# A two-layer recurrence under a dense filler: the forget gate's products last, in a bank of their own, and VectorE's long operations in smaller parts

**Profile.** The page is one execution under the profiler, slowest core; times in us unless marked ns, Lnnn a source line. Parts: engine busy times, 40 slices in busy tenths (PEclk is TensorE's granted clock), DMA queues, the critical chain, the costliest instruction groups (busy, mean ns, idle before and its releaser), DMA issues. The chain is left out here.

```text
span 1115.4 us, 54596 instructions
## 1 busy us (share of the span) xinstructions
PE 1079.2 (97%) x21946; PEld 979.4 (88%) x21946; DVE 818.1 (73%) x3458; ACT 586.4 (53%) x2147; POOL 279.3 (25%) x861
## 2 busy tenths in 40 slices
PE   6889999999999999999999998899999999999998
PEld 5889999999999999999999987688888888888877
DVE  7667877877877877777777676686666666676697
ACT  4456666566566566566565543433333333334486
POOL 3523323323333333333333320380000000000041
PEclk8759999999999999999999999999999999999999
DMA  8302120120220100000001110000000000000022
GB/s 258 103 23 59 56 63 25 56 65 23 61 60 26 57 18 29 14 23 23 9 4 27 16 15 12 1 2 2 2 2 2 2 1 2 2 3 2 4 90 82
DMA packets 54913, 36.91 MB, mean 33 GB/s; under 512 B 25560, under 2 KB 53514, under 8 KB 54668
## 3 DMA queue, kind: packets, MB, share of 16 engines
q1 hardware_dynamic: 54060, 33.12, 10.4%
q10 hardware_dynamic: 608, 0.30, 0.1%
HBM read 28.42 MB, written 4.98 MB: 30 GB/s over the span
## 5 line engine op out<-in xcount | busy, mean ns | idle before, releaser
L611 ACT ACTIVATE gel<-bank,seq 128x256 f32<-128x256 f32 x256 | 121.5, 475 | 214.7 <-PE bank L1253 211.9
L1251 PE MATMUL bank<-XHL,WE 128*128 128x256 f16 x768 | 209.9, 273 | 8.2 <-DVE XHL L842 3.4
L1251 PE MATMUL bank<-GH,WE 128*128 128x256 f16 x768 | 209.1, 272 | 2.4 <-DVE GH L868 2.0
L1253 PE MATMUL bank<-XHL,WE 128*128 128x256 f16 x768 | 209.8, 273 | 0.0
L1252 PE MATMUL bank<-XHL,WE 128*128 128x256 f16 x768 | 209.7, 273 | 0.0
L1253 PE MATMUL bank<-GH,WE 128*128 128x256 f16 x768 | 209.4, 273 | 0.0
L1252 PE MATMUL bank<-GH,WE 128*128 128x256 f16 x768 | 209.3, 273 | 0.0
L1363 PE MATMUL bank<-LH,seq 128*128 128x16 f16 x6144 | 194.4, 170 | 9.9 <-DVE LH L908 9.6
L1363 PEld LDWEIGHTS bank<-LH,seq 128*128 128x128 f16 x6144 | 171.5, 96 | 30.1 <-DVE LH L908 14.1
L428 POOL TENSOR_TENSOR RH<-rf,RH 128x32 f16<-128x32 f32 x256 | 63.7, 249 | 420.0 <-ACT RH L568 419.8
L1253 PE MATMUL bank<-seq 128*128 128x64 f16 (+2 forms) x1088 | 163.7, 208 | 0.0
(11 more groups left out here) (210 smaller groups left out, 2641.2 us busy)
## 6 DMA issues: line engine op xcount, KB each, us to landing
stage<-in_L_cond_ew SPq DMA_DIRECT2D x64, 128.0 KB, 2.1
stage<-in_L_cond_W SPq DMA_DIRECT2D x32, 256.0 KB, 3.6
XHL<-in_x SPq DMA_DIRECT2D x8, 512.0 KB, 9.0
out<-WE SPq DMA_DIRECT2D x16, 256.0 KB, 2.2
stage<-in_L_cond_sw SPq DMA_DIRECT2D x2, 1024.0 KB, 6.2
scratch<-rows SPq DMA_DIRECT2D x96, 8.0 KB, 2.1
stage<-in_L_cond_Wx SPq DMA_DIRECT2D x1, 1024.0 KB, 9.0
stage<-in_L_cond_Wh SPq DMA_DIRECT2D x1, 1024.0 KB, 11.1
```

Source lines behind the costliest of these rows:

```text
L611: nc.scalar.activation(gel[:, m % 2, :], banks[m % len(banks)][:, 0:256], ACT.Gelu_apprx_tanh, scale=scale, bias=bias).then_inc(s["a_g"], 1)
L1251: MM(out_, w(HI), x(HI), start=start, stop=False, skip_group_check=True)
L1253: return MM(out_, w(HI), x(LO), start=False, stop=stop, skip_group_check=True)
```

**Timings so far.**

| | before |
|---|---|
| time, median of 3 runs | 1118.82 us (1118.76 to 1119.28) |
| the profiled execution | 1117.36 us, span 1115.4 us |
| PE busy | 1079.2 us (97%), 21946 products |
| DVE busy | 818.1 us (73%), 3458 instructions |
| ACT busy | 586.4 us (53%), 2147 instructions |
| POOL busy | 279.3 us (25%), 861 instructions |

**Computes.**

```python
# layer 0: RNN            h = tanh(h @ Wh + x_t @ Wx + b)
# layer 1: LSTM
h_bar = xp_t + prev_h @ Wh              # 4 * 256 columns: i, f, o, g
i = sigmoid(h_bar[:, 0:H]); f = sigmoid(h_bar[:, H:2*H])
o = sigmoid(h_bar[:, 2*H:3*H]); g = tanh(h_bar[:, 3*H:4*H])
next_c = f * prev_c + i * g
next_h = o * tanh(next_c)
# layer 2: shared expert (256 -> 1024 -> 256, gelu) and 2 of 4 routed experts
# layer 3: x + a low-rank adapted pair of 256 x 256 matrices
```

**Modification.** In a step TensorE issues 8 products w_lo*h_hi of i and g, 4 products w_hi*h_hi of f, waits for the low part of h, issues 8 products of i and g with h_hi and h_lo side by side (32 columns), then 8 more of f and 8 of o. The products w_hi*h_lo of i and g go to the second half of their bank; their tangent reads the first half alone, so this small term is left out of i and g. The tangent of i and g is one instruction and that of f a second one. The forget gate has a bank with four slots of four steps, the output gate two slots of four steps in one bank. VectorE's split of the layer's output (one pair of operations per 16 steps) becomes four pairs, one per 4 steps; the addition of the shared expert becomes two halves in later steps; two subtractions per block go from VectorE to GpSimd. The filler's table and the steps of other operations are set anew.

```diff
-FIG_TILES = [2, 3, 0, 1, 6, 7]
+IG_TILES = [0, 1, 6, 7]
+F_TILES = [2, 3]
 O_TILES = [4, 5]
...
-        FIG, OB = bank[0:2], bank[2:4]
+        IG, FB, OB = bank[0:2], bank[2], bank[3]
...
             def lstm_gates(blk, u):
                 n = blk * U + u
-                act.wait_ge(s["pe_fig"], n + 1)
-                nc.scalar.activation(tfig[:], FIG[u // H % 2][:, 0:6 * H * B].rearrange(
-                    "p (m t b) -> p m t b", m=6, t=H)[:, :, u % H, :],
-                    ACT.Tanh, scale=0.5 / S_LSTM).then_inc(s["a_fig"], 1)
+                act.wait_ge(s["pe_ig"], n + 1)
+                z = IG[n // H % 2][:, 0:NIG * H * B].rearrange("p (m t b) -> p m t b", m=NIG, t=H)
+                nc.scalar.activation(tig[:], z[:, :, u % H], ACT.Tanh, scale=0.5 / S_LSTM).then_inc(s["a_ig"], 1)
+                act.wait_ge(s["pe_f"], n + 1)
+                slot = n // H % F_SLOTS
+                z = FB[:, slot * C * H * B:(slot + 1) * C * H * B].rearrange("p (m t b) -> p m t b", m=C, t=H)
+                nc.scalar.activation(tf[:].rearrange("p (m b) -> p m b", m=C), z[:, :, u % H], ACT.Tanh,
+                                     scale=0.5 / S_LSTM).then_inc(s["a_f"], 1)
...
-            def split_x2(blk, piece):
-
-                at = bass.ds(blk * U, U)
...
+            def split_x2(blk, quarter):
+
+                n = blk * U + quarter * H
+                at = slice(n, n + H)
+                dve.wait_ge(s["v_x2"], n + H)
+                V.tensor_copy(xhl[:, HI, :, at], xcb[:, :, at]).then_inc(s["v_x2p"], 1)
+                dve.wait_ge(s["v_x2p"], n // H * 2 + 1)
+                V.tensor_tensor(xhl[:, LO, :, at], xcb[:, :, at], xhl[:, HI, :, at], ALU.subtract
+                                ).then_inc(s["v_x2p"], 1)
...
-                V.scalar_tensor_tensor(fc[:], tf, 1.0, c2[:], ALU.add, ALU.mult)
-                V.scalar_tensor_tensor(ig[:], ti, 1.0, tg, ALU.add, ALU.mult).then_inc(s["v_ig"], 1)
+                V.scalar_tensor_tensor(ig[:], ti, 1.0, tg, ALU.add, ALU.mult)
+                dve.wait_ge(s["a_f"], n + 1)
+                V.scalar_tensor_tensor(fc[:], tf[:], 1.0, c2[:], ALU.add, ALU.mult).then_inc(s["v_fc"], 1)
...
-                for z, tile in fig:
+                for i, tile in enumerate(IG_TILES):
                     for c in range(C):
-                        for h in (HI, LO):
-                            MM(z, LW[:, h, 1, c, tile * P:(tile + 1) * P], LH[:, old, HI, c],
-                               start=False, stop=False, skip_group_check=True)
-                if not isinstance(n, int) or n > 0:
+                        MM(z_ig[:, 0, i], w(LO, c, tile), LH[:, old, HI, c], start=False, stop=False,
+                           skip_group_check=True)
+                if u % H == 3 and 2 <= turn < TURNS - 2:
+                    pe.wait_ge(s["a_f_seed"], turn - 1)
+                for i, tile in enumerate(F_TILES):
+                    for c in range(C):
+                        MM(z_f[:, i], w(HI, c, tile), LH[:, old, HI, c], start=False, stop=False, skip_group_check=True)
+                if n > 0:
                     pe.wait_ge(s["v_hl"], n)
-                for z, tile in fig:
+                for i, tile in enumerate(IG_TILES):
                     for c in range(C):
-                        last = MM(z, LW[:, HI, 1, c, tile * P:(tile + 1) * P], LH[:, old, LO, c],
-                                  start=False, stop=(c == C - 1), skip_group_check=True)
-                last.then_inc(s["pe_fig"], 1)
+                        last = MM(z_ig[:, :, i], w(HI, c, tile), LH[:, old, :, c], start=False, stop=(c == C - 1),
+                                  skip_group_check=True)
+                last.then_inc(s["pe_ig"], 1)
+                for i, tile in enumerate(F_TILES):
+                    for c in range(C):
+                        MM(z_f[:, i], w(LO, c, tile), LH[:, old, HI, c], start=False, stop=False, skip_group_check=True)
+                        last = MM(z_f[:, i], w(HI, c, tile), LH[:, old, LO, c], start=False, stop=(c == C - 1),
+                                  skip_group_check=True)
+                last.then_inc(s["pe_f"], 1)
...
-HALVES = [0, 3, 2, 2, 2, 2, 2, 3, 0, 3, 2, 3, 2, 3, 2, 1]
+HALVES = [0, 3, 2, 2, 2, 3, 2, 2, 0, 3, 2, 2, 2, 3, 2, 2]
+HALVES_LOW = [0, 3, 2, 3, 2, 3, 2, 2, 0, 3, 2, 2, 1, 2, 2, 3]
...
-SPLIT_WINDOWS = (0, 0, 3, 13)
+QUARTERS = (4, 9, 14)
+SUMS, SUMS_LAST, ADD_Y = (0, 3), (0, 1), (1, 2)
```

More of the change, by code:

```diff
@@ L53 @@
 SEGMENTS = [(0, HEAD), (HEAD, WRIST), (WRIST, T)]
-FIG_TILES = [2, 3, 0, 1, 6, 7]
+IG_TILES = [0, 1, 6, 7]
+F_TILES = [2, 3]
 O_TILES = [4, 5]
+NIG = len(IG_TILES)
+TURNS = T // H
+F_SLOTS, O_SLOTS = 4, 2
 def build_program(nc, a, out, scratch):
@@ L87, in build_program @@
         ones_pad = sb("ones_pad", [P, 256], F16)
-        gate_bias = sb("gate_bias", [P, 8 + C], F32)
+        gate_bias = sb("gate_bias", [P, NIG + 3 * C], F32)
+        bias_ig, bias_o = slice(0, NIG), slice(NIG, NIG + 2 * C)
+        bias_f = slice(NIG + 2 * C, NIG + 3 * C)
         idf = sb("idf", [P, P], F32)
@@ L100, in build_program @@
         LH = sb("LH", [P, 2, 2, C, B], F16)
-        tfig = sb("tfig", [P, 6, B], F32)
+        tig = sb("tig", [P, NIG, B], F32)
+        tf = sb("tf", [P, C * B], F32)
         to = sb("to", [P, C * B], F32)
@@ L243, in expert_piece @@
             return stage[0][:, at], S_W1, part_(HI), part_(LO)
-        EXPERT_WINDOWS = (1, 5, 7, 9, 11)
+        EXPERT_WINDOWS = (1, 9, 12, 13, 15)
         PIECES = 2 * E * N_MATRIX
@@ L319, in _ @@
                     load_x(1, quarter)
-                for i, tile in enumerate(FIG_TILES + O_TILES):
+                for i, tile in [*enumerate(IG_TILES), *enumerate(O_TILES, NIG), *enumerate(F_TILES, NIG + 2 * C)]:
                     sp.dma_start(gate_bias[:, i:i + 1], a["L1_cond_b"][tile * P:(tile + 1) * P].rearrange("(p o) -> p o", o=1)
@@ L432, in rnn_step, with x_lo @@
                     split_x1(n // H - 1, n % H)
+                places = X_LO if blk else X_LO_FIRST
+                if blk < NB - 1 and r in places:
+                    x_lo(blk + 1, places.index(r))
+            def x_lo(blk, c):
+                pool.wait_ge(s["a_xr"], 2 * blk + c)
+                nc.gpsimd.tensor_tensor(XR[:, LO, c], X[:, c, :, blk * U:(blk + 1) * U].rearrange("p b t -> p t b"),
+                                        XR[:, HI, c], ALU.subtract).then_inc(s["p_xr"], 1)
             def split_x1(k, part_):
@@ L455, in _ @@
             pool.wait_ge(s["ld_gate_bias"], 16 * 8)
-            for part_, scale in ((slice(0, 4), S_LSTM), (slice(4, 6), 2 * S_LSTM), (slice(6, 8), S_LSTM)):
+            g, o = slice(C, NIG), slice(NIG, NIG + C)
+            for part_, scale in ((slice(0, C), S_LSTM), (g, 2 * S_LSTM), (o, S_LSTM), (bias_f, S_LSTM)):
                 nc.gpsimd.tensor_scalar(gate_bias[:, part_], gate_bias[:, part_], scale, None, ALU.mult
                                         ).then_inc(s["p_gate_bias"], 1)
-            nc.gpsimd.memset(gate_bias[:, 8:8 + C], 0.0).then_inc(s["p_gate_bias"], 1)
+            nc.gpsimd.memset(gate_bias[:, NIG + C:NIG + 2 * C], 0.0).then_inc(s["p_gate_bias"], 1)
             for it in range(NB - 1):
@@ L492, in _ @@
                 pool.wait_ge(s["p_bias"], steps)
-            pool.wait_ge(s["v_y"], NB + 1)
+            pool.wait_ge(s["v_y"], 2 * NB + 2)
             for b in range(B):
@@ L593, in seeds, with seed @@
[L593 to L600, removed]
+            def seed(place_, tiles, done):
+                n = tiles.stop - tiles.start
+                act.wait_ge(s["p_gate_bias"], 5)
+                nc.scalar.activation(place_.rearrange("p (m t) -> p m t", t=H * B),
+                                     gate_bias[:, tiles].rearrange("p (m o) -> p m o", o=1).to_broadcast(
+                                         [P, n, H * B]), ACT.Copy).then_inc(s[done], 1)
@@ new lines, in seed_f, with seed_o @@
+            def seed_f(n):
+                turn = n // H
+                if n % H == 2 and 2 <= turn < TURNS - 2:
+                    act.wait_ge(s["a_tc"], n + 1)
+                    slot = (turn + 2) % F_SLOTS
+                    seed(FB[:, slot * C * H * B:(slot + 1) * C * H * B], bias_f, "a_f_seed")
+            def seed_o(n):
+                turn = n // H
+                if n % H == 0 and 1 <= turn < TURNS - 1:
+                    act.wait_ge(s["a_tc"], n + 1)
+                    slot = (turn + 1) % O_SLOTS
+                    seed(OB[:, slot * 2 * C * H * B:(slot + 1) * 2 * C * H * B], bias_o, "a_o_seed")
@@ L602, in x_hi, with seed_ig @@
+            def seed_ig(n):
+                turn = n // H
+                if n % H == H - 1 and turn < TURNS - 2:
+                    act.wait_ge(s["a_tc"], n + 1)
+                    seed(IG[turn % 2][:, 0:NIG * H * B], bias_ig, "a_ig_seed")
             def x_hi(blk, c):
@@ L644, in block_steps @@
                     if not first and u > 0:
-                        for m in done_tiles(u - 1):
```

(171 more changed lines are left out.)

53 lines of the change are left out of this document (4 added, 49 removed).

**Estimate beforehand.** The prediction took TensorE's products and the h-to-h loop to bind together: about 0.2 us per step, at most 51 us over 255 steps, discounted for VectorE to 0.14 us per step, 36 us, giving 1083 us (range 1064 to 1104).

**Outcome.** The edit saved 2.9% of the run time.

The changed kernel takes 1085.69 us (median of 4 runs, 1084.36 to 1086.62) against 1118.79 us for the kernel before (4 runs): a ratio of 0.9709, with a 95% interval of 0.9688 to 0.9730. That is 33 us less. The forecast was 1083 us, with a range of 1064 to 1104 us.

A forecast was written before the change was run, and what follows sets the result against it.

The forecast's parts named there:

- two limits hold at once: In a recurrent step, TensorE (busy 248.47 of 250 us) and the loop from h to h (2.47 us) both bind.
- TensorE's work falls by what eight products take: Per recurrent step, 36 products in place of 44, about 26 ns each: 0.21 us less of TensorE.
- The loop's gain: From one h to the next: 0.40 us less waiting for products, about 0.1 lost twice, leaving about 0.2 us per step.
- handing two subtractions from VectorE to GpSimd is relief: Two block-wide subtractions leave VectorE, busy 2.0 us of a step, so long operations reach the next gate sooner; no separate size.
- the 51 us that both limits allow: Over 255 scan steps, about 0.2 us each at most; VectorE's in-order list cuts it to 0.14 us per step, 36 us.

**Why the prediction was right, and where it was off.**

The main cause is that a step issues 36 products in place of 44. With the new gates alone (bank, order, second tangent and fewer products, VectorE's long operations left as before) the kernel took 1079.25 us, 0.9656 of the time before; with the same gates and the eight products put back it took 0.9942 of it. So the eight products carry 2.9% of the time, 32 us, and putting the forget gate last, by itself (with its bank and its second tangent), about 6 us. The eight could go because the term w_hi*h_lo of i and g is left out of the result. The wide products do compute it, from the high and the low part of h side by side, but into the second half of the bank, and nothing reads that half. The same term of o is added up by VectorE, and that of f has products of its own.

**That two limits hold at once.** The prediction said that TensorE's products (0.21 us less per step) and the loop from one h, the LSTM's output, to the next (about 0.2 us less) bind together. Two runs on the changed kernel show that each counts. With the number of products unchanged and the tangent of i and g held back by eight of them, the time rose by 1.4% of the time before, 15 us. With eight products added behind the filler (the shared expert's products), off the loop, it rose by 1.9%, 21 us. The traces show where one limit takes over from the other. Before, the first product began on average 0.10 us after h. With the new gates and the eight products put back ahead of the tangent, the tangent came 0.21 us sooner after the first product (0.89 for 1.10 us), but TensorE began 0.24 us after h and the way from the tangent to the next h grew from 1.17 to 1.23 us: a shorter loop alone paid only 6 us. Fewer products in the old order were not run.

**That TensorE's work falls by what eight products take.** 16 and 32 columns cost the same here: in the changed kernel twelve products of 16 columns lie between 441.03 and 441.33 us of the trace, and the eight of 32 columns between 441.33 and 441.53, 25 ns each in both. The Trainium skill, page "TensorE: Matmul & The Clock Gate", section "Back-to-back issue gap", gives one floor of about 25 ns for 1 to 64 columns; by that rule a wider product is free up to 64 columns. The trace agrees for 16 and 32 columns, with its 25 ns. In the whole kernel the traces show 1660 fewer products (20286 for 21946), where 8 times 256 would be 2048: the change also issues the output gate's products with x for 4 steps at a time in place of 8, which makes 384 more of them, of half the width.

**The loop's gain was sized a little too small, by one term.** The prediction took 0.2 us: 0.40 for sixteen products fewer ahead of the tangent, less 0.1 for the wait for the low part of h, less 0.1 for the second tangent. In a step of the changed kernel in which TensorE begins 0.06 us after h, as it did in most steps before, it is 0.79 us from the first product to the tangent, against 1.10 us before: 0.31 us less, as the first two terms say. From the tangent to the next h it is 452.16 - 451.00 = 1.16 us, against 403.86 - 402.74 = 1.12 us before: the second tangent cost 0.04 us. So most steps before were about 2.47 us long, and such a step after is 2.20 us long, 0.27 us less.

**The step that failed: that handing two subtractions from VectorE to GpSimd is relief.** It was counted as one of the things that ease VectorE's list. With both put back on VectorE, the kernel took 1077.75 us, a ratio of 0.9642 in place of 0.9709: the move cost 7.5 us. While GpSimd ran one, for 0.8 to 1.0 us, the operation of VectorE on the loop took 0.80 us instead of 0.19, or 0.68 instead of 0.18: 27 such operations took over 0.4 us, and every one began during a subtraction of GpSimd and ended about 0.05 us after it. With the subtraction on VectorE (0.61 us) the longest executions of i*g and c were 0.38 and 0.24 us, and TensorE's idle time ahead of the output gate's products with x, which wait for VectorE, fell from 10.3 to 4.1 us. The Trainium skill, page "SBUF — State Buffer", section "Who interferes with whom", says that a VectorE instruction with two inputs in SBUF (the memory that holds the engines' operands) contends with a GpSimd instruction that reads SBUF. The trace agrees: i*g and c, each with two inputs in SBUF, ended within 0.06 us of the end of GpSimd's operation, and the reduction from PSUM beside it kept its 0.21 us.

**Why the forecast of 1083 us was only 3 us off.** That is in part luck. It discounted the 51 us that both limits allow to 36, on the grounds that VectorE's long operations would reach the next gate. The measured 33 us come about otherwise: the gates bring 38, the move to GpSimd takes 7.5 back, and dealing out VectorE's long operations in smaller parts gives 1.5 us, which the intervals don't separate from zero. With the gates alone the tangent came on average 0.35 us sooner after the first product than before (0.75 for 1.10 us), but the first product came 0.12 us later after h (0.23 for 0.10), and from the tangent to the next h it took 0.08 us more (1.24 for 1.17). In such late steps TensorE is still at the filler, in one step of the whole change 0.32 us long; that an unevenly dealt filler is the reason is likely, but no run shows it.

**What to carry to other kernels.**

Where a loop across engines is as long as the work that fills it, shortening one of them alone pays little: here the new order without fewer products brought 6 us of the 38. Look at when the filling engine starts after the value it waits for. Here 0.06 us said that the loop held, 0.3 us that the filler did. The small products cost by their number here, 25 ns each at 16 and at 32 columns, so work is saved by issuing fewer of them; for i and g this was had by leaving a small term out, not by computing it more cheaply. Since nothing reads the second half of the wide products of i and g, eight products of 16 columns with the high part alone would give the same i and g, and they would not have to wait for the low part of h; no run tried it. Before an operation is handed from VectorE to GpSimd, look at what VectorE does on its critical path in that time, and at whether it reads two operands from SBUF.

**What the runs showed of the hardware.**

TensorE's busy share told little: it was 248.47 of 250 us in a kernel whose steps waited for h. The same subtraction of 128x256 took 0.61 us on VectorE and 0.82 us (median of 30; up to 1.06) on GpSimd, so it was slower there as well as in the way.

```profile
L447 POOL TENSOR_TENSOR seq<-X,seq x30: 807/817/1064, 37.1 to 585.8; 128x256 f16<-128x256 f32 x30
```
